# Four expert weight rows moved into the expert slots, output weights and x pairs re-timed, and the first slot's transpose placed behind four more z projections

### What does this kernel compute?

```python
xn = layernorm(x)                                  # x: (8, 2048, 1024) f32
x = x + attn_ref(xn, ...) + ffn_ref(xn, gate_w, expert_w)

def attn_ref(x, in_proj_w, conv_w, conv_b, norm_w, out_proj_w, dt_bias, A_log, D):
    z, xBC, dt = split(x @ in_proj_w)              # 2048, 2048 + 2*128, 32 heads
    xBC = silu(causal_conv4(xBC) + conv_b)
    x_part, B, C = split(xBC)
    dt = softplus(dt + dt_bias); A = -exp(A_log)
    # scan over tokens, per head: state = state*exp(A*dt) + (x*dt) B ; y = state C
    y = y + x_part * D
    g = y * silu(z)
    g = g * rsqrt(mean(g**2) + 1e-5) * norm_w
    return g @ out_proj_w

def ffn_ref(x, gate_w, expert_w):                  # 8 experts of 1024 x 1024, top 2
    w, sel = top_k(x @ gate_w.T, 2); w = softmax(w)
    return sum over the two experts e of w_e * (x @ expert_w[e].T)
```

### What does the change do?

The room in SBUF that the projection weights (WT) share with expert 4 becomes one of expert 7, whose rows 0 to 3 are loaded in slots 2, 5, 8 and 11 and no longer in steps 30 to 36 of the x stage. Slot 0 waits for 60 rows, slot 16 for all 64, and the register's bound keeps slots 0 to 15 from expert 7. The 16 output weight loads skip those four slots. The first pair of x chunks is loaded in slots 22 and 23 in place of 17 to 20, the second in 31 and 32 in place of 29 to 32, and the first pair's transposes move accordingly. On TensorE slot 0's transpose stands behind four of the last six z projections.

```diff
--- before.py
+++ after.py
@@ -28,7 +28,7 @@
 NEAR = 3
 G_AFTER = [4, 7, 10, 13]
 BT_AFTER = [17, 20]
-XT_AFTER = [23, 25, 27, 29, 37, 38]
+XT_AFTER = [26, 27, 29, 30, 37, 38]
 Y_AFTER = [33, 34, 35, 36]
 NXU = 36
 NZU = 64
@@ -39,6 +39,8 @@
 N_SEG = 13
 HOT_AT = [15, 17, 20, 22]
 IDS_AT = [18, 20, 23, 25]
+LATE_ROW_AT = [2, 5, 8, 11]
+WOUT_AT = [s for s in range(20) if s not in LATE_ROW_AT]
 
 
 C_CW = 0
@@ -342,8 +344,8 @@
 
         XR = [at("XR%d" % i, D, F32, room(i % 8, 2 * (i // 8)))
               for i in range(NCH)]
-        WT = [at("WT%d" % i, NK * 128, BF16, room(i, 4)) for i in range(NWT)]
-        XNT = [at("XNT%d" % i, D, BF16, room(i % 8, 6 + i // 8))
+        WT = [at("WT%d" % i, NK * 128, BF16, room(i, 7)) for i in range(NWT)]
+        XNT = [at("XNT%d" % i, D, BF16, room(i % 8, 6 - 2 * (i // 8)))
                for i in range(NCH)]
 
         DTR = at("DTR", 512, F32, room(0, 5))
@@ -663,12 +665,14 @@
                                 in_=XC[b][:, sl]).then_inc(out_st[b], 16)
 
             for s in range(NSLOT):
-                if s < 16:
-                    out_weights(s)
-                if 17 <= s < 21:
-                    pair_x(0, s - 17)
-                if 29 <= s < 33:
-                    pair_x(1, s - 29)
+                if s in WOUT_AT:
+                    out_weights(WOUT_AT.index(s))
+                if 22 <= s < 24:
+                    pair_x(0, 2 * s - 44)
+                    pair_x(0, 2 * s - 43)
+                if 31 <= s < 33:
+                    pair_x(1, 2 * s - 62)
+                    pair_x(1, 2 * s - 61)
                 if s == 33:
                     chunk_z(0)
                 slot_out(s)
@@ -789,9 +793,8 @@
                 store_z(u)
 
             e.wait_ge(xn_act, NCH)
-            EARLY = ([(i, k) for i in range(4) for k in range(NK)]
-                     + [(7, k) for k in range(NK)]
-                     + [(4, k) for k in range(NWT, NK)]
+            EARLY = ([(i, k) for i in range(5) for k in range(NK)]
+                     + [(7, k) for k in range(NWT, NK)]
                      + [(6, k) for k in (0, 4, 5, 6)])
             LATE = ([(6, k) for k in (1, 2, 3, 7)]
                     + [(5, k) for k in range(NK)])
@@ -819,13 +822,15 @@
                     rows = []
                 for i, k in rows:
                     expert_row(i, k)
-                if n >= 30 and n % 2 == 0:
-                    expert_row(4, (n // 2 - 1) % NWT)
                 if n == 33:
                     slot_in(0)
                     slot_in(1)
             for s in range(2, NSLOT):
                 slot_in(s)
+                if s == LATE_ROW_AT[0]:
+                    e.wait_ge(we_ld, 16 * (NK * NE - NWT))
+                if s in LATE_ROW_AT:
+                    expert_row(NE - 1, LATE_ROW_AT.index(s))
 
             def fetch_first(c):
                 b = c % NXC
@@ -1104,6 +1109,8 @@
 
             def slot_expert(s):
                 if s == 0:
+                    e.wait_ge(we_ld, 16 * (NK * NE - NWT))
+                if s == NCH:
                     e.wait_ge(we_ld, 16 * NK * NE)
                 if s < 2:
                     e.wait_ge(acc0, NXU - 1 + s)
@@ -1113,7 +1120,7 @@
                 reg = e.alloc_register("slot%d" % s)
                 e.reg_load(reg, ESI[0:1, s:s + 1])
                 first = e.snap(reg, donate=True, min_val=s // 16 * D,
-                               max_val=(NE - 1) * D)
+                               max_val=(NE - 1 - (s < NCH)) * D)
                 held = e.get_value_cache()
                 for k in range(NK):
                     if s == NSLOT - 1 and k == 4:
@@ -1199,8 +1206,10 @@
                 if k1 == 16:
                     li.then_inc(o_mm, 1)
 
+            for u in range(z_after(NXU - 1), NZU - 2):
+                z_proj(u)
             slot_transpose(0)
-            for u in range(z_after(NXU - 1), NZU):
+            for u in range(NZU - 2, NZU):
                 z_proj(u)
             e.wait_ge(route, 1)
             for s in range(NSLOT):
@@ -1407,8 +1416,9 @@
                              scale=float(DI ** -0.5),
                              accum_out=SS[:, c:c + 1]).then_inc(ssq, 1)
 
+            z_out(NZU - NZL + 2)
             slot_t_out(0)
-            for u in range(NZU - NZL + 2, NZU):
+            for u in range(NZU - NZL + 3, NZU):
                 z_out(u)
             for s in range(NSLOT):
                 if s + 1 < NSLOT:
@@ -1418,8 +1428,8 @@
                     sx_out(i // 2, i % 2)
                 if s + 1 in Y_AFTER:
                     y_out(0, Y_AFTER.index(s + 1))
-                if 2 <= s < 18:
-                    out_weight(s - 2)
+                if s - 2 in WOUT_AT:
+                    out_weight(WOUT_AT.index(s - 2))
             square(0)
             yt_out(0, 0)
             yt_out(0, 1)
@@ -1793,7 +1803,7 @@
                 if s + 1 in BT_AFTER:
                     b_out(BT_AFTER.index(s + 1))
                 slot_out(s)
-                if s == 28:
+                if s == 29:
                     decay_x(0)
                 if s == 33:
                     skip_x(0)
```

### What does the profiler show before the change?

One profiled execution on the slowest core, in us unless ns is written; L12 is line 12 of the kernel. 1 busy time (PEld: TensorE's weight loads), 2 busy tenths in 40 slices (PEclk: granted clock), 3 DMA queues, 4 the chain that ended last, 5 costly groups with the idle time before them and its releaser, 6 DMA issues.

```text
span 627.8 us, 12415 instructions; the slowest of 8 cores (618.5 to 627.8 us)
## 1 busy us (share of the span) xinstructions
PE 596.5 (95%) x3686; PEld 305.4 (49%) x3686; DVE 411.4 (66%) x473; ACT 387.5 (62%) x504; POOL 186.5 (30%) x279
## 2 busy tenths in 40 slices
PE   1799999999999999989999999999989999999997
PEld 1755444443444444435555555555445555545543
DVE  3683687896999996812333422345787887887873
ACT  2464676839666676734554423335498888888853
POOL 3376322121131133022222212220354444243422
PEclk9999999999999999979999999999989999999999
DMA  8989999999999999957998864572599999998956
GB/s 181 287 279 150 191 189 203 203 198 184 202 191 190 190 206 199 207 145 224 258 265 252 223 179 133 138 206 80 150 289 294 315 330 310 280 298 235 259 128 202
DMA packets 72382, 135.68 MB, mean 216 GB/s; under 512 B 7232, under 2 KB 30016, under 8 KB 72320
## 3 DMA queue, kind: packets, MB, share of 16 engines
q0 software_dynamic: 23888, 54.88, 48.7%
q1 hardware_dynamic: 48432, 80.00, 40.0%
HBM read 112.66 MB, written 39.58 MB: 243 GB/s over the span
## 4 chain that ended last, share of the span: by engine, by line
PE 70%; DMA 10%; DVE 7%; issue 4%; ACT 4%; POOL 2%; DVEq 2%; ACTq 0%; POOLq 0%; SPq 0%
PE PA L1123 21%; PE PZ L1194 17%; PE PA L939 8%; PE PZ L962 7%; DVE ACC L1475 4%; DMA sxd<-SXF 4%; DMA XST<-xnd,IDX 3%; PE PT L1100 3%; DMA WZ<-wz 2%; PE PT L1179 2%; PE PT L1166 2%; PE PT L1091 2%; PE PT L1168 2%; PE PA L1148 2%; DVEq L1474 1%
## 5 line engine op out<-in xcount | busy, mean ns | idle before, releaser
L1475 DVE SCALAR_TENSOR_TENSOR ACC<-XB,CF,ACC 128x1024 f32<-128x1024 bf16 x108 | 137.6, 1283 | 37.9 <-ACT ACC L1290 31.8
L1123 PE MATMUL PA<-WE,XTT 128*128 x624 | 141.3, 379 | 0.1
L939 PE MATMUL PA<-XN,WT 128*128 128x512 bf16 x576 | 130.2, 379 | 1.5 <-ACT ACC L1290 1.5
L1709 DVE TENSOR_SCALAR YST<-PA,WSL 128x1024 bf16<-128x1024 f32 x39 | 50.1, 1284 | 113.2 <-PE PA L1123 109.4
L1194 PE MATMUL PZ<-WOUT,GTT 128*128 128x512 bf16 x512 | 120.8, 380 | 1.2 <-DVE XC L1782 1.2
L962 PE MATMUL PZ<-WZ,XN 128*128 128x512 bf16 x480 | 114.1, 385 | 0.5 <-ACT ZST L1308 0.5
L1373 ACT COPY XTT<-PT 128x1024 bf16<-128x1024 bf16 x39 | 39.4, 1011 | 85.1 <-PE PT L1100 85.1
L1123 PEld LDWEIGHTS PA<-WE,XTT 128*128 128x128 bf16 x624 | 59.6, 98 | 65.0 <-issue 0.5
L939 PEld LDWEIGHTS PA<-XN,WT 128*128 128x128 bf16 x576 | 56.2, 98 | 68.8 <-issue 2.5
L1194 PEld LDWEIGHTS PZ<-WOUT,GTT 128*128 128x128 bf16 x512 | 48.9, 98 | 56.6 <-issue 3.1
L962 PEld LDWEIGHTS PZ<-WZ,XN 128*128 128x128 bf16 x480 | 46.6, 99 | 56.4 <-issue 4.3
(11 more groups left out here) (160 smaller groups left out, 698.2 us busy)
## 6 DMA issues: line engine op xcount, KB each, us to landing
WE<-we POOLq DMA_DIRECT2D x64, 256.0 KB, 22.7
ysd<-YST SPq DMA_DIRECT2D x39, 256.0 KB, 3.0
XR<-x SPq DMA_DIRECT2D x16, 512.0 KB, 21.3
sxd<-SXF SPq DMA_DIRECT2D x32, 256.0 KB, 15.7
WOS<-wo SPq DMA_DIRECT2D x16, 512.0 KB, 6.3
XF<-sxd SPq DMA_DIRECT2D x32, 256.0 KB, 8.9
SZ<-szd SPq DMA_DIRECT2D x16, 512.0 KB, 7.7
XC<-x SPq DMA_DIRECT2D x16, 512.0 KB, 11.9
```

The costliest lines, as they stand in the source:

```text
L939: li = e.matmul(PA[:, (n % 2) * 1024 + j * 512: (n % 2) * 1024 + (j + 1) * 512], WT[b][:, k * 128:(k + 1) * 128], XN[:, k * L + half * D + ...
L1123: li = e.matmul(PA[:, (s % 2) * 1024 + j * 512: (s % 2) * 1024 + (j + 1) * 512], XTT[s % 2][:, k * 128:(k + 1) * 128], WE[k][:, bass.ds(fi ...
L1475: li = e.scalar_tensor_tensor(ACC[b][:], XB[b][:, 4 - t:1028 - t], CF[:, C_CW + ft * 4 + t:C_CW + ft * 4 + t + 1], ACC[b][:], ALU.mult, AL ...
L1709: e.tensor_scalar(YST[s % 2][:], PA[:, (s % 2) * 1024:(s % 2 + 1) * 1024], WSL[:, s:s + 1], None, ALU.mult).then_inc(e_ev, 1)
```

### What were the times without the change?

| What | Value |
|---|---|
| median of 3 runs | 628.09 us (626.53 to 667.87) |
| profiled execution: its own time | 629.42 us |
| profiled execution: span of the slowest core (6) | 627.8 us |
| spans of the 8 cores | 618.5 to 627.8 us |
| PE busy | 596.5 us (95%) |
| DVE, ACT, POOL busy | 411.4, 387.5, 186.5 us |
| expert row load (`WE<-we`), issue to landing, median | 22.7 us |
| x pair piece (`XF<-sxd`), issue to landing, median | 8.9 us |

### What was predicted before the run?

TensorE was taken to bound the kernel there, with one hole: 628.1 us less 6.9 (4.1 idle, 2.8 low clock) gives 621.2, plus 0.3 for small waits: 621.5 us, range 618 to 626 us.

### Did it help?

Faster: a run takes 0.53% less time than it did.

The changed kernel took 623.43 us in the median of 7 executions (621.72 to 624.6), the kernel before 627.16 us beside it, 3.7 us more. The ratio is 0.9947, 95% interval 0.9924 to 0.9971: faster by 0.53%, and within 2%. The profiled execution took 622.24 us. Ratios are taken without the executions in which one die's cores were held at a lower clock, such as the 667.87 us in the table of before, and medians of the time over all executions, so a ratio is not exactly the quotient of two medians (here 0.9941).

The account below looks back on a forecast made before the run.

Parts of the forecast that it names:

- the sum: Hole and low clock before slot 0 come to 6.9 us on the slowest core; median 628.1 falls to 621.2, plus 0.3.
- The main cause: Before slot 0, the first token gather queues behind expert rows in GpSimd's queue, landing after 21.74 us; TensorE idles 4.1 us.
- the low clock after the wait: From 270 to 278 us, granted clock 0.50 then 0.80 costs TensorE another 2.8 us.
- four z's would cover the wait: Before slot 0's turn, four z's of about 1.7 us each, some 7 us of work, cover the 4.1 us idle stretch.
- ScalarE's wait on a z's store: In the z projections before slot 0, ScalarE may wait a microsecond for the store of the z's.
- the slowest core's loss is the median's: The 6.9 us of hole and clock on the slowest core comes off the median whole, 628.1 to 621.2 us.
- small waits cost 0.3 us: Waits for the z's store and the first x transpose's pair add 0.3 us, giving 621.5 us.
- The rival, late rows that hold up gathers: In the expert slots, four late rows each delay the following slot's gather 4.1 us: 638 us; slower by over 2%, chance 0.04.

### Why the prediction held, and where its size was off

The prediction was 621.5 us, in a range of 618 to 626 us, and within 2% at 0.93; the median came out at 623.43 us. Direction, range and the main mechanism held, a hole before the first expert slot that closes with the moved rows; one step of the mechanism, taken by itself, and the size did not. The gain was forecast as 6.6 us and measured as 3.7 us. That the time came within 2 us of the forecast is in part luck: the sum started from 628.1 us, and the kernel before stood at 627.16 us beside the change.

**The main cause.** Before the change TensorE waited up to 4.9 us for the first slot's gathered tokens, because expert weight rows queued ahead of their gather in GpSimd's DMA queue held it up; by the sum, the low clock after the wait cost up to 2.8 us more. With the four rows left out of the kernel before, and the transpose, the output weights and the x pairs where they were, the ratio was 0.9921 (0.989 to 0.9951), no smaller a gain than the whole change's 0.9943 (0.9922 to 0.9964) beside it. The time from the gather's issue to its landing fell from about 21.5 to 9.5 us on the core that had been slowest, the wait was gone on all eight cores, and the stretch behind it ran at a granted clock of 1.00 in place of 0.50.

**That four z's would cover the wait.** The change also moved slot 0's transpose behind four z projections, to give the gather more time. This step failed: as a cover by itself it doesn't work. The sum held some 7 us of z's against a wait of 4.1 us, and allowed a microsecond for ScalarE's wait on a z's store. With the turn alone moved behind the z's the kernel's ratio was 0.9983 (0.995 to 1.0015): ScalarE had to wait twice 2.8 us for the store of an earlier z before it could empty the next, and TensorE waited 2.25 and 1.51 us for it. The rows that held the gather held the stores too: on core 0 a z's store took 6.0 us to land in that kernel and 2.3 us in the one without the four rows. With the turn put back and the rows moved, the wait was gone all the same, at 0.996 (0.9928 to 0.9992). In the whole change the z's run without a break, since the rows are gone, and aren't needed as a cover.

**That the slowest core's loss is the median's.** This is the mis-sized term. The 4.1 us of wait and 2.8 us of clock were read from the profiled execution's slowest core, and there the sum was right: on core 6 the last eight z's and the first two turns took 21.9 us before (261.90 to 283.79 us) and 14.9 us after (262.14 to 277.08 us), and the slowest core's span went from 627.8 to 620.7 us, 7.1 us less for 6.9 forecast. But the profiled execution before, 629.42 us, was 2.3 us over the median of 627.16 beside the change, and the one after, 622.24 us, 1.2 us under its own median of 623.43. Of the 7.2 us between the two profiled times 3.7 us are left between the medians. So a profile at the slow end was compared with one at the fast end. The kernel before profiled once more showed a slowest core with a wait of 3.7 us and 1.6 us of clock, 5.3 us in place of 6.9. And the time is that of the slowest of eight cores: with the wait gone another core's loss comes to the front. In a second profile of the changed kernel that was core 2, where TensorE had waited 3.28 us for ScalarE near 154 us and ran at a granted clock of 0.83 in the 10 us around it. With both kernels on one chip the mean span of all cores fell from 623.0 to 620.6 us, 2.4 us, and the median of the slowest one from 628.4 to 624.0 us; 28 of 96 cores' spans were over 625 us before and 2 of 80 after.

**That small waits cost 0.3 us.** They cost more in the slots: the mean length went from 158.1 to 159.0 us, with waits of up to 1.1 us for the last piece of the first x pair, which is now loaded two pieces to a slot. The wait is not all of it, as the four cores without it took 158.3 to 158.8 us. With that pair's transposes one slot later the slots were back at 158.1 us on seven of eight cores. Whether that reaches the end isn't settled: the time's ratio stayed at 0.9947 (0.9921 to 0.9974).

**The rival, late rows that hold up gathers.** The four rows, now loaded in the slots, might have held up the gathers there and cost 16 us. It didn't happen: no core waited for a gather in the slots of the changed kernel. On core 6 the DMA engines were busy 0.24 to 0.47 of the time from 262 to 274 us where they had been at 0.62 to 0.94.

Left open: what the move of the turn adds to that of the rows (0.13% between two ratios whose intervals overlap), and how the rows hold a gather up: by their place ahead of it in its own queue, or by their share of the engines. For the wait the two rows behind the gather hardly count, as the profile has them issued at 268.94 us on core 6 and the gather landed at 269.36 us; what they did to the stores after it no run tried alone.

### What carries over to other kernels?

Before work is moved ahead to cover a late transfer, ask what that work itself needs from the same DMA engines: here the cover waited for its own stores. Take bytes away from the full stretch first, into one where the engines have room. And a loss read on the slowest core of one profile was here the upper end of the gain: look at the same wait on all cores, compare the profiled time with the median, and ask which core ends last once it is gone.

### What did the runs show of the hardware?

The clock before the slots fell with the longer waits in the profile of the kernel before: on cores 4, 6 and 7, after waits of 4.9, 4.1 and 4.3 us, and on none of cores 0, 2, 3 and 5 after 1.9, 3.0, 2.5 and 3.3 us. In the second profile of the same kernel it fell on the two cores with 3.7 us and not on those with 1.7 us and less. The length of the wait doesn't settle it alone: with only the turn moved, core 7 was at 0.50 from 274 to 276 us after a wait of 2.5 us, shorter than the 3.0 and 3.3 us after which the clock stayed up. The Trainium skill, TensorE: Matmul & The Clock Gate, section "Part 1: The HAM clock gate", tells of a gate that passes fewer clock pulses depending on how busy TensorE has been; the traces agree, with 0.50 in the stretch after an almost idle one. With its low clock the wait of 4.1 us cost core 6 some 7 us in all: 21.9 us for work that took 14.9 us after the change.

GpSimd itself was held while it issued row loads: 18.84 us before one such load, for which the profile shows no releaser, in the kernel before on core 6, and 14.9 to 20.4 us on cores 0, 1 and 7 with the turn alone moved. In the changed kernel, core 6, the longest such wait is 11.0 us, and it is earlier, before a projection weight. On the seven cores of the first profile that waited for the gather, GpSimd issued the next row loads 0.3 to 0.5 us before the gather landed. That its queue has no room for more is an inference; no run tried it alone.
